# TensorE's four pairs of ballast products taken out of a one-core decoder layer

### What does this kernel compute?

```python
x = _layernorm(x + _L0_attn_ref(x, ...))            # gated linear attention: per token and head an 8x8
                                                    # system A x = q, A = decayed sum of beta k k^T + lambda
x = _layernorm(x + _L0_xattn_ref(x, ctx, ctx, ...)) # 16-head cross attention over 154 context rows
x = _layernorm(x + _L0_ffn_ref(x, ...))             # 16 experts, all computed, 128 -> 512 -> 128, top 4 mixed
```

### What was edited?

`keep_warm` and its four calls are removed. No wait, no other instruction and no buffer is changed.

```diff
-            def keep_warm(bank, n):
-
-                for _ in range(n):
-                    mm(PS[:, bank, :], ident, xT_sb[:, 0, :], start=True, stop=True)
-
...
             pe.wait_ge(s["eliminated"], 1)
-            keep_warm(5, 2)
             solutions(0)
...
             front(1, ("rep", 5))
-            keep_warm(5, 2)
             x1_transposes(0)
...
             maxima_transposes(0)
-            keep_warm(5, 2)
             pe.wait_ge(s["v_ready"], 1)
             pe.wait_ge(s["gate_ready"], 2)
...
             front(1, ("tr", 4))
-            keep_warm(0, 2)
             x2_transposes(0)
```

### Where does the old version spend its time?

How to read it: one execution, slowest core, us unless ns; L and a number is a source line. 1 busy time by engine, 2 the same in 40 slices (tenths; PEclk the granted TensorE clock), 3 DMA queues, 4 the chain that set the end, 5 groups by cost and what they waited for, 6 DMA issues and landing times.

```text
span 380.5 us, 5350 instructions
## 1 busy us (share of the span) xinstructions
PE 336.9 (89%) x1712; PEld 241.2 (63%) x1712; DVE 301.3 (79%) x558; ACT 234.1 (62%) x416; POOL 171.7 (45%) x184
## 2 busy tenths in 40 slices
PE   8996725786979789999999998899899999999994
PEld 4363212233534559999677897459798888888874
DVE  3799898977899889999778788464586788888865
ACT  3576532657457474564388436674875877877864
POOL 4908877600500014434314189305567896345413
PEclk9999676899999999999999999999999999999999
DMA  6100000000320001131115135103322232443122
GB/s 194 34 2 2 0 0 1 0 0 1 92 76 0 2 0 57 55 111 58 64 49 158 64 115 185 35 2 110 113 83 88 84 89 84 106 112 77 64 55 58
DMA packets 19180, 23.59 MB, mean 62 GB/s; under 512 B 6696, under 2 KB 8640, under 8 KB 19152
## 3 DMA queue, kind: packets, MB, share of 16 engines
q1 hardware_dynamic: 19152, 23.25, 20.1%
HBM read 22.68 MB, written 0.56 MB: 61 GB/s over the span
## 4 chain that ended last, share of the span: by engine, by line
PE 65%; DVE 17%; ACT 9%; issue 4%; POOL 4%; ACTq 0%; DVEq 0%; POOLq 0%
PE PS L720 14%; PE PS L706 7%; PE PS L708 7%; PE PS L707 7%; PE PS L739 3%; PE PS L738 3%; PE PS L740 3%; PE PS L581 2%; DVE PS L1332 2%; PE PS L594 2%; PE PS L548 2%; PE PS L560 2%; POOL tmp L1247 2%; POOL M L1248 2%; PE PS L587 2%
## 5 line engine op out<-in xcount | busy, mean ns | idle before, releaser
L1282 POOL TENSOR_TENSOR w1H<-wrep,onesq 128x512 fp32r<-128x512 f32 x32 | 41.5, 1297 | 165.5 <-PE PS L708 117.1
L1063 ACT ACTIVATE hid<-PS,b_sb 128x512 f32<-128x512 f32 x72 | 48.6, 687 | 46.0 <-PE PS L708 45.6
L720 PEld LDWEIGHTS PS<-wrep,hid 128*128 128x128 f32 x544 | 70.6, 191 | 6.4 <-issue 1.6
L720 PE MATMUL PS<-wrep,hid 128*128 128x128 f32 x544 | 71.7, 275 | 0.4 <-ACT hid L1063 0.4
L706 PE MATMUL PS<-x2H,w1H 128*128 128x512 f32 x126 | 55.2, 438 | 0.2 <-ACT hid L1063 0.2
L708 PE MATMUL PS<-x2H,w1L 128*128 128x512 f32 x126 | 49.5, 393 | 0.0
L707 PE MATMUL PS<-x2L,w1H 128*128 128x512 f32 x126 | 49.4, 392 | 0.0
L1755 DVE TENSOR_TENSOR OsbR<-PS,hidR 128x512 fp32r<-128x512 f32 x56 | 38.7, 691 | 12.8 <-ACT hidR L1077 11.1
L1073 ACT ACTIVATE PS<-PS,b_sb 128x512 f32<-128x512 f32 x56 | 37.1, 662 | 16.9 <-PE PS L708 12.7
L1284 POOL TENSOR_TENSOR w1L<-wrep,w1H 128x512 fp32r<-128x512 f32 x32 | 41.9, 1309 | 2.5
L497 PE MATMUL PS<-xT_sb,wrep 128*128 128x512 f32 x52 | 28.3, 644 | 9.7 <-ACT qinv L910 8.2
(11 more groups left out here) (309 smaller groups left out, 706.0 us busy)
## 6 DMA issues: line engine op xcount, KB each, us to landing
wrep<-in_w1T SPq DMA_DIRECT2D x32, 256.0 KB, 2.8
wrep<-in_w2T SPq DMA_DIRECT2D x18, 256.0 KB, 2.7
gateT<-gate_rows SPq DMA_DIRECT2D x14, 256.0 KB, 3.2
Akk<-in_w2T SPq DMA_DIRECT2D x4, 256.0 KB, 3.8
Akv<-in_w2T SPq DMA_DIRECT2D x4, 256.0 KB, 3.5
M<-in_w2T SPq DMA_DIRECT2D x4, 256.0 KB, 3.5
xT_sb<-in_xT SPq DMA_DIRECT2D x2, 256.0 KB, 2.6
x_sb<-in_xTok SPq DMA_DIRECT2D x1, 512.0 KB
```

What stands on the lines that cost most here:

```text
L720: last = mm(PS[:, y_bank(u), t * P:(t + 1) * P], hid[:, u % 2, c, t * P:(t + 1) * P], w2_sb[:, u % 2, c, :], start=(c == 0), stop=(c == FC ...
L1063: A(hid[:, u % 2, c, :], PS[:, h_bank(b, n), :], ACT.Gelu, bias=b1_sb[:, u % 2, c:c + 1]).then_inc(s["gelu_ready"], 1)
L1282: Gp.tensor_tensor(chunks(w1H), chunks(w1_sb), bc(onesq[:], 1, FC), ALU.mult).then_inc(wh_ready[k], 1)
```

### How long did it take before?

| | before |
|---|---|
| median of 3 runs | 382.78 us (382.69 to 383.33) |
| profiled execution, its time | 382.3 us |
| its span | 380.5 us |
| PE busy | 336.9 us (89%) |
| DVE busy | 301.3 us (79%) |
| ACT busy | 234.1 us (62%) |
| mean granted TensorE clock | 0.973 |

### Faster or slower?

The kernel now needs 0.62% more time.

The kernel without the ballast takes 385.42 us (median of 8 runs, 384.68 to 386.40) against 382.97 us for the kernel before in the same session (8 runs, 382.61 to 383.58). The ratio is 1.0062, with a 95% interval from 1.0050 to 1.0074: the change costs 2.45 us. The profiled execution took 385.12 us, with a span of 383.3 us and a mean granted clock of 0.955 (before: 382.3, 380.5 and 0.973).

What follows compares the result with a forecast made beforehand. Up to about 142 us no engine was taken as full (TensorE, VectorE and ScalarE wait for each other), later TensorE bounds. Terms +0.3, +0.3, +0.7 and +0.7 us sum to +2.0 us, 384.8 us, range 382.6 to 387.0 us.

Steps and rivals of the forecast that it cites:

- removing the products gives back almost nothing: At all four calls: three end before what follows is ready; only the second's removal gives back, 0.1 to 0.2 us at most.
- the clock falls at the first, third and fourth places: Before the solutions, cross scores and x2 transposes: holes grow to about 3.7, 2.1 and 2.4 us and the clock falls.
- the first fall costs 0.3 us: Ahead of the solutions: first call removed costs +0.3 us, since VectorE paces the head outputs behind it.
- the clock falls ahead of the cross queries one time in four: Second call, ahead of the x1 transposes: +1.7 us if the clock falls, one chance in four; otherwise -0.1 us.
- The +0.3 us that the sum had for the second place: Ahead of the x1 transposes: -0.1 us, or +1.7 us at one chance in four, together +0.3 us.
- each fall lasts for two to three microseconds of work: At the first, third and fourth places: half clock each time for two to three microseconds of work.
- the third and fourth cost 0.7 us each: Scores: +0.7 us, ScalarE's exponentials hiding part; x2 transposes: +0.7 us, as transposes, first expert chunks and logits run slower.
- The sum: Whole kernel: +0.3, +0.3, +0.7 and +0.7 us for the four calls, +2.0 us in all, giving 384.8 us.

### Why was the prediction right in its sum and wrong in its terms?

The main cause of the loss is TensorE's clock. Without the ballast it falls from full to half ahead of the cross-attention scores (107.4 to about 114.2 us) and again at the x2 transposes (138.1 to about 141.5 us), and the work behind each waits for a slower TensorE: +1.69 and +1.22 us in the profiled execution, which with a start 0.15 us earlier make up its 2.8 us; in the medians the change cost 2.45 us. With the ballast put back at these two places alone (ahead of the scores and ahead of the x2 transposes) the kernel took 382.93 us against 383.45 us of the kernel before; with all products kept in place but cut to 16 columns it took 385.70 us, as slow as with none. Both together say that the work of those two calls, and neither the instructions nor the first two calls, is what the kernel had bought.

- **That removing the products gives back almost nothing: right.** Three of the four calls ended before VectorE was ready, and what follows them starts no earlier. Behind the second, the only one that stood in the chain, the x1 transposes did start 0.18 us earlier against the start mark (75.90 in place of 76.08 us), but the cross queries behind them only 0.03 us (77.72 in place of 77.75), since the transposes then took 1.10 us in place of 0.94 us: VectorE finished the last part of x1 only when they had begun.
- **That the clock falls at the first, third and fourth places: right.** At the first it fell 3.7 us earlier (at about 66.4 us, in place of 70.1 us).
- **That the first fall costs 0.3 us: too much for this execution, and within the range of the others.** The head outputs took 5.23 us as against 5.24 us: VectorE paces them, and the kernel before had half clock there too for most of that time. The stretch up to the scores kept its length within 0.02 us. Where the half clock lasted through nearly all of the head outputs (with the third call alone, and with the short products) they took 5.68 and 5.65 us, and the stretch was 0.4 us longer.
- **That the clock falls ahead of the cross queries one time in four: not seen.** In the five profiles that lack this ballast (or have it short) the clock stayed full from 76 us at least until just ahead of the scores, at 107 us. The +0.3 us that the sum had for the second place measured -0.03 us.
- **That each fall lasts for two to three microseconds of work: wrong for the third place.** There the clock was at half for 6.8 us, with TensorE busy in 5.6 us of them. At the fourth it was at half for 3.4 us, with 3.1 us of work, close to what was forecast.
- **That the third and fourth cost 0.7 us each: the terms that were mis-sized.** The third measured 1.69 us. The prediction took ScalarE's exponentials to hide part of it; but at half clock the scores and the sums behind them take so long (4 products in 2.30 us, 2 in 1.71 us) that ScalarE waits instead, and the chain has only TensorE in it for 5.9 us. The length counts as well: with only the third call left out, half clock lasted 3.4 us there in the one trace, and the place cost 0.96 us. The fourth measured 1.22 us here, and 3.6 us in the two kernels that lacked the fourth ballast and kept the third. The prediction put part of it on the x2 transposes, but they took 1.10 us as before, since the clock fell behind them; the first expert products took 2.69 us in place of 1.47 us.
- **The sum.** Forecast +2.0 us, measured +2.45 us: two terms near nothing where 0.6 us was expected, and two at 2.9 us where 1.4 us was expected, offset each other. The direction was right by the mechanism; that the size came out within 0.5 us is in part luck, since the split between the places was wrong.

What the ballast at a place is worth depends on the others. Leaving out the last call alone cost 4.4 us (387.44 us against 383.07 us), more than leaving out all four, because the half clock then lasted about 10 us in place of 3.4 us. Where only the last call, or all but the third, was missing, the clock fell 0.3 and 0.5 us behind the start of the x2 transposes and stayed at half for 10.2 us. In the kernel without any call, and in the one with short products, it fell 1.7 and 2.1 us behind that start and stayed at half for 3.4 us. In these two the x2 transposes also start about 1.7 us later against the start mark, because of the loss at the third place; that this shift is what made the fall short is likely, but not shown, as there is one trace of each kernel.

Even the same code does not meet the fall at the same point. Up to the first call all eight profiled kernels are the same, and in them the clock's first fall came between 31.3 and 32.4 us behind the start mark. The Trainium skill, page "TensorE: Matmul & The Clock Gate", section "Part 1: The HAM clock gate (the "warmup" mystery)", says that what watches the activity runs freely and doesn't restart with the kernel, so that the same kernel varies from run to run. With the variation these falls agree; the free running itself is shown by none of them.

Open: some executions cost far more than the profiled ones of the same kernel. With call 3 alone left out, two of ten runs took 388.84 and 389.10 us, and with call 4 alone standing, single runs reached 389.97 us. None of these was traced; that they are longer stretches of half clock is likely (their mean granted clocks were lower, 0.949 in both of the first two against 0.969 in the traced one) but not shown. Left open as well is what exactly ends the half clock; only its effect was measured.

### What carries over to other kernels?

Where engines hand small results to each other, look at TensorE's granted clock beside its waits: a hole of 2 us was free here by the chain of waits and was still paid for by the work behind it. Here ballast that ended before the next operand was ready cost nothing, and its value was set by what came behind and by how long the half clock lasted: 0 to 0.4 us where VectorE paces (first place), 1.0 to 1.9 us where products at half clock take longer than ScalarE (third), 1.2 to 3.6 us ahead of a dense start (fourth). Test such calls in groups and by several runs, since one taken out alone cost more here (4.4 us) than all of them (2.45 us).

### What was not expected of the hardware?

The half clock can last through full work. In the kernel that leaves out only the last call TensorE is shown busy for 2.00 of every 2.00 us from 138 to 144 us, and yet the clock stays at 0.50 until about 145.7 us:

```profile
138.00:140.00 2.00, 2.00 (x7) 1.52 (x6) 1.06 (x1) 1.89 (x9) 0.00 (x0) 0.50 0.00 0
140.00:142.00 2.00, 2.00 (x12) 2.00 (x10) 0.00 (x0) 1.36 (x4) 0.00 (x0) 0.50 0.00 0
142.00:144.00 2.00, 2.00 (x7) 1.71 (x7) 1.41 (x3) 0.00 (x0) 0.00 (x0) 0.50 0.00 0
144.00:146.00 2.00, 2.00 (x6) 1.41 (x5) 1.93 (x3) 1.37 (x2) 0.58 (x1) 0.57 0.00 0
```

From 139.9 to 142.3 us that work is twelve products of 16 columns (the logits), at 0.21 us each. They count as busy in the profile, as the short ballast did, which held no clock either. The products from 142.34 us on are 512 columns wide, and they too ran at half clock until 145.7 us.

At half clock a product of 128x512 in a dense row took 0.43 us in the chain, and at full clock 0.23 to 0.24 us. Two pieces of the chain that ended last in the kernel after, 4 us apart:

```profile
139.13 0.43 PE PS L825
...
143.02 0.24 PE PS L702
```

The Trainium skill, page "TensorE: Matmul & The Clock Gate", section "Wait — 56ns, not 53.3ns?", gives 426.7 and 215.7 ns from start to start for 512 columns; the first agrees with the 0.43 us, the second is about 8% under what is measured here.
